# Second attention: a third scan buffer, the queries' rotary sum on VectorE, and the low half of the outputs on TensorE and ScalarE

## The diff under test

In the passes with a scan beside them, VectorE makes the queries' rotary sum itself: the sine part into its buffer, the cosine part in place in PSUM, then the sum of both; the keys stay as they were. The buffer of the queries' cosine part becomes a part of a third buffer for scan units, so that GpSimd adds the product of unit i - 3 before it makes the input of unit i. TensorE subtracts the high half of an output from bank 7 with a matmul by minus the identity, and ScalarE writes the rest as the low half; VectorE's subtraction goes away there. In the last pass, without a scan, the engines keep their parts.

```diff
@@ -185,6 +185,7 @@
 
 
 NUNIT = NU * DS
+POOL_ROPE = (1,)
 SCAN_BESIDE = [[]] + [list(range(NU * _s, NU * (_s + 1))) for _s in range(DS)]
 _n = NUNIT
 assert _n == NUNIT
...
@@ -301,10 +302,11 @@
         vp, at = carve(at, [2, T, D])
         qr, at = carve(at, [2, 2, S])
         rp0 = at
-        rp, at = carve(at, [2, S])
+        rp1, at = carve(at, [S])
         rtmp, at = carve(at, [S])
+        rp = (carve(at, [S])[0], rp1)
+        bx2, at = carve(at, [NE, S])
         pt, at = carve(at, [PT_COLS])
-        at += S
         op0 = at
         op, at = carve(at, [2, G2, S], BF16)
...
-        mem_later = ScanMem(dl, du, bx, da, bb, cb, PS[:, 5], qf, qres, on, rec)
+        mem_later = ScanMem(dl, du, (bx[:, 0], bx[:, 1], bx2), da, bb, cb, PS[:, 5], qf, qres, on, rec)
         ht_f = ht[:].rearrange("p q k n -> p (q k n)").bitcast(F32).rearrange("p (i k n) -> p i k n", i=2, k=2)
-        mem_first = ScanMem(carve(at_hm, [EC, S])[0], carve(at_gf, [EC, S])[0], carve(0, [2, NE, S])[0],
+        mem_first = ScanMem(carve(at_hm, [EC, S])[0], carve(at_gf, [EC, S])[0],
+                            (carve(0, [NE, S])[0], carve(NE * S, [NE, S])[0]),
                             hid[:].rearrange("p (i j) n -> p i j n", i=2), carve(at_on, [2, S])[0],
                             carve(at_on + 2 * S, [S])[0], PS[:, 7], carve(onp0, [2, S])[0],
                             carve(onp0 + 2 * S, [2, S])[0], ht_f[:, 0], ht_f[:, 1])
...
@@ -444,6 +447,9 @@
 
             mine = list(range(NCH_ALONE)) if alone else list(range(NCH_ALONE, NCH)) if first else []
             fxt = ht if alone or first else htx
+            nbx = len(mem.bx)
+            by_pool = POOL_ROPE if scan_beside else (0, 1)
+            by_dve = [w for w in range(2) if w not in by_pool]
             spa = spa_alone if alone else spa_later
 
 
...
@@ -783,7 +789,10 @@
 
                     def scores(h):
 
-                        pe.wait_ge(s_["rope_f"], 2 * (h + 1))
+                        if by_pool:
+                            pe.wait_ge(s_["rope_f"], len(by_pool) * (h + 1))
+                        for w in by_dve:
+                            pe.wait_ge(s_["a_free"], a_pos["qk", h, w] + 1)
                         for u in range(2):
                             bank_b()
                             for j in range(2):
...
@@ -808,6 +817,12 @@
                                                         pt[:, at + P * kt:at + S], start=kt == 0,
                                                         stop=kt == TURNS[-1][-1])
                         last.then_inc(s_["o_full"], 1)
+
+                    def subtract_hi(h):
+
+                        pe.wait_ge(s_["o_hi"], h + 1)
+                        nc.tensor.matmul(PS[:, 7], negb, op_at(h // G2)[:, 0, h % G2], start=False, stop=True,
+                                         skip_group_check=True).then_inc(s_["o_rest"], 1)
 
                     def project_out(g, t):
                         n = CHUNK_AT["wo", g]
...
@@ -925,6 +940,8 @@
                                 project_out(*wos[1])
                             elif ahead:
                                 project_qk(s + 1, 0 if wos else 1)
+                            if s >= 3 and scan_beside:
+                                subtract_hi(s - 3)
                             if turning:
                                 turn(s - 2, 2)
                             for w in range(2 - len(wos), 2 if ahead else 0):
...
@@ -1399,6 +1416,10 @@
                                                      bias=col("bv2", h)).then_inc(s_["o_hi"], 1)
                             if 2 <= s < H2 + 2:
                                 turn_out(s - 2, 2)
+                            if s >= 3 and scan_beside:
+                                act.wait_ge(s_["o_rest"], h + 1)
+                                nc.scalar.activation(op_at(h // G2)[:, 1, h % G2], PS[:, 7], ACT.Identity,
+                                                     bias=col("bv2", h)).then_inc(s_["o_lo"], 1)
                             if joined and s == STEPS - 2:
                                 inv_root(lnx, STATS_X)
                             if joined and s == STEPS - 1:
...
                         for i in units:
                             s, u = divmod(i, NU)
-                            if i >= 2:
-                                add_product(i - 2)
+                            if i >= nbx:
+                                add_product(i - nbx)
                             pool.wait_ge(s_[f"b_in{s % 2}"], 16 * (s // 2 + 1))
-                            if i >= 2:
-                                pool.wait_ge(s_["y_acc"], i - 1)
+                            if i >= nbx:
+                                pool.wait_ge(s_["y_acc"], i - nbx + 1)
                             nc.gpsimd.tensor_tensor(
-                                mem.bx[:, i % 2], mem.du[:, NE * u:NE * (u + 1)],
+                                mem.bx[i % nbx], mem.du[:, NE * u:NE * (u + 1)],
                                 mem.bb[:, s % 2].unsqueeze(1).to_broadcast([P, NE, S]),
                                 ALU.mult).then_inc(s_["bx_done"], 1)
 
...
@@ -1648,21 +1669,21 @@
                         for s in range(STEPS):
                             if s:
                                 inputs(scans[s])
-                            for w in range(2 if s < H2 else 0):
-
-                                pool.wait_ge(s_["rope_in"], 2 * s + w + 1)
+                            for i, w in enumerate(by_pool if s < H2 else ()):
+
+                                pool.wait_ge(s_["rope_in"], len(by_pool) * s + i + 1)
                                 pool.wait_ge(s_["a_free"], a_pos["qk", s, w] + 1)
                                 if s >= 2:
                                     pool.wait_ge(s_["b_full"], 2 * (s - 1))
-                                nc.gpsimd.tensor_tensor(halves(qr[:, s % 2, w]), halves(rp[:, w]), rother[w],
+                                nc.gpsimd.tensor_tensor(halves(qr[:, s % 2, w]), halves(rp[w]), rother[w],
                                                         ALU.add).then_inc(s_["rope_f"], 1)
                             if s == 0:
                                 if scan_beside:
                                     pool.wait_ge(s_["du_done"], EC)
                                 inputs(scans[s])
                         if scan_beside:
-                            add_product(NUNIT - 2)
-                            add_product(NUNIT - 1)
+                            for i in range(NUNIT - nbx, NUNIT):
+                                add_product(i)
                         pool.wait_ge(s_["ln_rows"], ROWS_MOE)
                         if between:
                             ones()
...
@@ -1836,17 +1857,27 @@
 
 
                         src = full_a()
-                        if s:
-                            dve.wait_ge(s_["rope_f"], 2 * (s - 1) + w + 1)
+                        if s and w in by_pool:
+                            dve.wait_ge(s_["rope_f"], len(by_pool) * (s - 1) + by_pool.index(w) + 1)
                         bias = col("bk2" if w else "bq2", s)
-                        nc.vector.scalar_tensor_tensor(rp[:, w], src, bias, ropet[:, 0], ALU.add,
-                                                       ALU.mult).then_inc(*own.one())
                         half = P // 2
+                        if w in by_pool:
+                            nc.vector.scalar_tensor_tensor(rp[w], src, bias, ropet[:, 0], ALU.add,
+                                                           ALU.mult).then_inc(*own.one())
                         for a, z in ((0, half), (half, 0)):
-                            sem = Af.one() if z == 0 else (s_["rope_in"], 1)
+                            sem = own.one() if w in by_dve else Af.one() if z == 0 else (s_["rope_in"], 1)
                             nc.vector.scalar_tensor_tensor(
                                 rother[w][a:a + half], halves(src)[z:z + half], bias[z:z + half],
                                 halves(ropet[:, 1])[z:z + half], ALU.add, ALU.mult).then_inc(*sem)
+                        if w in by_dve:
+                            dve.wait_ge(*own.now())
+                            nc.vector.scalar_tensor_tensor(src, src, bias, ropet[:, 0], ALU.add,
+                                                           ALU.mult).then_inc(*own.one())
+                            dve.wait_ge(*own.now())
+                            if s >= 2:
+                                dve.wait_ge(s_["b_full"], 2 * (s - 1))
+                            nc.vector.tensor_tensor(halves(qr[:, s % 2, w]), halves(src), rother[w],
+                                                    ALU.add).then_inc(*Af.one())
 
                     def out_lo(h):
 
...
@@ -1989,7 +2020,7 @@
                                 inverse_sums(s - 1)
                             if len(wos) > 1:
                                 add_out(*wos[1])
-                            if 3 <= s < STEPS - 1:
```

(18 more changed lines are left out.)

## The program it belongs to

```
# rotary attention ("second attention"), per head, HD = 128
q = h @ wq + bq ; k = h @ wk + bk ; v = h @ wv + bv
q = q * cos + rotate_half(q) * sin            # the same for k
probs = softmax(causal(q @ k.T / sqrt(HD)))
out = (probs @ v) ; return out @ wo + bo
# state space scan, 512 channels, 16 states
state = state * dA + (d_t * u_t)[..., None] * B_t[:, None, :]
y_t = einsum('ben,bn->be', state, C_t)
```

## Baseline

| what | before |
|---|---|
| median of 3 runs, us | 2718.55 |
| profiled execution, us | 2718.42 |
| its span, us | 2716.6 |
| granted TensorE clock, mean | 0.898 |
| TensorE busy, us | 2243.1 (83%) |
| VectorE busy, us | 1844.1 (68%) |
| ScalarE busy, us | 1301.6 (48%) |
| GpSimd busy, us | 1229.2 (45%) |
| GpSimd rotary sum L1657, 128x512, shortest and median, us | 1.258, 1.274 |
| VectorE cosine part L1842, mean, us | 0.748 |
| VectorE low half of the outputs L1854, mean, us | 0.736 |
| ScalarE high half of the outputs L1398, mean, us | 0.690 |
| bf16 matmul of 512 columns, from one start to the next, us | 0.22 |

### Profiler output for the unedited kernel

The page is one execution under the profiler, slowest core; times in us unless marked ns, Lnnn a source line. Parts: engine busy times, 40 slices in busy tenths (PEclk is TensorE's granted clock), DMA queues, the critical chain, the costliest instruction groups (busy, mean ns, idle before and its releaser), DMA issues. The chain is left out here.

```text
span 2716.6 us, 28388 instructions
## 1 busy us (share of the span) xinstructions
PE 2243.1 (83%) x9928; PEld 1002.8 (37%) x9928; DVE 1844.1 (68%) x2565; ACT 1301.6 (48%) x2221; POOL 1229.2 (45%) x596
## 2 busy tenths in 40 slices
PE   3567566889978888889977888889978889799989
PEld 1221112445543223444543223444544223455544
DVE  5678885899964654898974663899974663644431
ACT  5455454565542554555542455555543355243431
POOL 2677871798831011598733011499753011211121
PEclk7777777899988899899987899899987999899989
DMA  5676422422223112322215102322215002211111
GB/s 200 176 219 215 159 71 59 147 82 94 90 56 79 44 30 65 133 81 90 93 41 97 40 12 82 112 88 89 89 44 118 32 13 82 83 58 62 62 59 62
DMA packets 74365, 238.47 MB, mean 88 GB/s; under 512 B 10912, under 2 KB 27808, under 8 KB 55024
## 3 DMA queue, kind: packets, MB, share of 16 engines
q1 hardware_dynamic: 48880, 152.76, 18.7%
q10 hardware_dynamic: 25344, 83.90, 9.5%
HBM read 190.35 MB, written 41.68 MB: 85 GB/s over the span
## 5 line engine op out<-in xcount | busy, mean ns | idle before, releaser
L2116 DVE TENSOR_REDUCE nm<-PS 128x1 f32<-128x512 f32 x512 | 333.3, 682 | 205.2 <-PE PS L1010 203.8
L1604 POOL TENSOR_TENSOR ys<-ys,region 128x1024 f32<-128x1024 f32 x128 | 340.7, 2662 | 109.3 <-DVE region L1825 109.3
L1615 POOL TENSOR_TENSOR region<-region 128x1024 f32<-128x1024 f32 x128 | 365.3, 2856 | 49.8 <-DMA region<-xd_d 20.3
L1498 ACT ACTIVATE region<-PS 128x1024 f32<-128x1024 f32 x256 | 258.1, 1022 | 239.5 <-PE PS L1021 234.8
L413 PE MATMUL PS<-ht,pair 128*128 128x512 bf16 x768 | 303.0, 394 | 77.9 <-ACT region L1295 23.4
L1657 POOL TENSOR_TENSOR region<-region 128x512 f32<-128x512 f32 x128 | 225.5, 1776 | 197.9 <-DVE region L1847 197.9
L1821 DVE TENSOR_TENSOR_SCAN region<-region 128x1024 f32<-128x1024 f32 x96 | 306.0, 3187 | 0.0
L415 PE MATMUL PS<-ht,pair 128*128 128x512 bf16 x768 | 302.6, 394 | 0.0
L414 PE MATMUL PS<-ht,pair 128*128 128x512 bf16 x768 | 302.4, 394 | 0.0
L1010 PE MATMUL PS<-region 96*128 96x512 bf16 x512 | 216.4, 430 | 85.0 <-DVE nm L2116 82.5
L1021 PE MATMUL PS<-region 99*128 99x512 bf16 x512 | 206.1, 423 | 38.8 <-ACT region L1498 37.0
(11 more groups left out here) (225 smaller groups left out, 4213.5 us busy)
## 6 DMA issues: line engine op xcount, KB each, us to landing
pair<-pair_d SPq DMA_DIRECT2D x96, 1024.0 KB, 5.2
region<-xd_d ACTq DMA_DIRECT2D x128, 256.0 KB, 3.4
pair<-chunks ACTq DMA_DIRECT2D x24, 1024.0 KB, 7.6
pair_d<-pair ACTq DMA_DIRECT2D x24, 1024.0 KB, 4.8
region<-stk_d SPq DMA_DIRECT2D x120, 128.0 KB, 5.8
stk_d<-region SPq DMA_DIRECT2D x20, 384.0 KB, 3.2
xt<-x SPq DMA_DIRECT2D x4, 1024.0 KB, 6.3
x_d<-xt SPq DMA_DIRECT2D x4, 1024.0 KB, 4.4
```

What stands on the lines that cost most here:

```text
L1498: nc.scalar.activation(pt1[:, n % 2, q - 1:q + 1], src, ACT.Exp, scale=SCALE1).then_inc(*Bf.one())
L1604: nc.gpsimd.tensor_tensor(y, y, mem.bx[:, i % 2], ALU.add).then_inc(s_["y_acc"], 1)
L1615: nc.gpsimd.tensor_tensor(mem.bx[:, i % 2], mem.du[:, NE * u:NE * (u + 1)], mem.bb[:, s % 2].unsqueeze(1).to_broadcast([P, NE, S]), ALU.mu ...
L2116: nc.vector.tensor_reduce(nm1[:, c % 2, i:i + 1], src, AX.X, ALU.max, negate=True).then_inc(*Af.one())
```

## On the chip

The edit cost 0.51% of the run time.

The changed kernel takes 2730.70 us (median of 7 runs, 2724.98 to 2733.85) where the kernel before takes 2716.28 us (median of 7 runs, 2712.01 to 2720.87). The ratio is 1.0051, with a 95% interval of 1.0037 to 1.0065: it is slower, by about 14 us or 0.5%. The profiled execution took 2729.82 us, with a span of 2728.0 us against 2716.6. The mean granted clock of TensorE was 0.901, against 0.898 before, so it does not explain the difference.

The account below looks back on a forecast made before the run. VectorE with GpSimd was taken to bound the early and last steps, TensorE the nine or so between; 19 us less in the former and 7 us more in the latter made 12 us less: 2706 us, 8 times in 10 between 2686 and 2724.

Parts of the forecast that it names:

- What bounds the stretch: Steps with scans beside the second attention: VectorE with GpSimd set the early and last ones, TensorE the nine or so between.
- Scans and GpSimd's operations exclude each other, and VectorE loses 2.1 us of a step: In VectorE-bound steps of 16.05 us, scans wait for GpSimd's operations, holding VectorE about 2.1 us a step.
- The third buffer and the lighter GpSimd give 1.0 us of the 2.1 back: In VectorE-bound steps, GpSimd loses a 1.27 us add and runs ahead, so 1.0 of 2.1 us held comes back.
- 19 us less in 8 steps of three passes: Early and last steps: a net gain of 0.8 us a step, times 8 steps and 3 passes.
- VectorE's own work: 0.2 us more a step: VectorE gains an add of 0.68 us and about 0.3 of drains, loses a subtraction of 0.74: 0.2 us more.
- TensorE's new matmul and its wait cost 7 us: TensorE-bound steps: one 0.22 us matmul, waiting for ScalarE's high half, costs 0.25 us, times 9 and 3.
- ScalarE's extra work is hidden: ScalarE's extra 0.7 us costs nothing, as ScalarE is busy only 44.55 of 80 us.

## Looking back

### Why the prediction was wrong

The forecast was 2706 us, 12 us less than before; it came to 2730.7, slower and outside the range of 2686 to 2724.

**The main cause is the third scan buffer.** With it taken out of the changed kernel, and everything else left, the kernel takes 2684.8 us, 46 us less; with all three buffers in use, but each addition of GpSimd waiting for one product more, as two buffers would make it, 2691.9 us, 39 us less; and with three buffers in rotation but the additions two units behind instead of three, 2683.3 us, 47 us less. So it is neither the memory of the buffer nor, since the second of these kernels keeps it, the order of GpSimd's operations, but that GpSimd may run ahead.

Some words for what follows: a step runs from one reciprocal of VectorE to the next, a pass has 15 of them, and the early ones are the first six; the first scan of a step is the one behind the row maxima, the second the one behind the reciprocal. The third buffer let GpSimd add older products, so that it hardly ever waited for a scan. Its only regular wait became the one for the keys' sine part, which VectorE makes shortly before the first scan of a step. From there GpSimd made its rotary sum and started an addition 0.27 us ahead of that scan, and so in each of the early steps of all three passes; the scan took 4.23 us instead of 2.26, and from the second step on the GpSimd operation that had queued behind the scan held the other one to 3.04. With two buffers GpSimd waits for the products instead. Its addition starts 0.08 us behind the second scan, which takes 2.26 us, and the first scan meets only the rest of an operation that GpSimd started 1.1 us ahead of it, and takes 3.42: the step lasts 15.13 us instead of 16.72. The waits of GpSimd from 1110 to 1400 us, which hold the second of the three passes, show the exchange. In the changed kernel:

```profile
POOL region L1678 <- DVE region L1869: 40.1, 16, 5.9
POOL ys L1625 <- DVE region L1846: 10.5, 3, 3.5
```

and with two buffers:

```profile
POOL ys L1625 <- DVE region L1846: 45.2, 18, 3.8
POOL region L1678 <- DVE region L1869: 6.0, 2, 5.3
```

(waiting line <- line waited for: us in total, times, longest; L1678 is GpSimd's rotary sum, L1869 the sine part, L1625 GpSimd's addition, L1846 the product.) GpSimd waits 50.6 us for these two in one kernel and 51.2 in the other; what it waits for decides where its next operation starts. In the kernel before it did not wait in the early steps at all: the time to spare, and with it the choice of where it is spent, came with the change.

The six early steps are 26 of the 42 us by which the three passes of the changed kernel are longer than with two buffers. The rest lies in the nine later steps, where the scans are held as well: in the second pass their 18 scans took 66.0 us in the changed kernel, 54.4 with two buffers and 53.6 in the kernel before.

Point by point:

- *What bounds the stretch.* The forecast said VectorE with GpSimd in the early and last steps, and TensorE between. Right in the main for the kernel before: in an early step VectorE was idle for 0.3 us and GpSimd never waited, and in six of the nine later steps of the second pass TensorE had no gap of more than 0.2 us in all. In the changed kernel VectorE is busy 78.67 of 80 us in the middle stretch as well, where it had 71.13, because the scans there are held longer.
- *Scans and GpSimd's operations exclude each other, and VectorE loses 2.1 us of a step.* Right: 2.18 us by the two scans of the step (2.54 and 4.16 us, against two free ones of 2.26; the forecast took a scan of 2.31 us for undisturbed, into which a GpSimd operation ran for 0.16 us). The Trainium skill, SBUF — State Buffer, section "Who interferes with whom", says that a VectorE instruction with two inputs in SBUF contends with a GpSimd instruction that reads SBUF. It calls the port pair that the two share an exclusive lock. The trace agrees with both: the scan issued at 1201.83 waited for the addition that ran until 1203.91, while the product with one input in PSUM always took 1.22 us, also with GpSimd at work.
- *The third buffer and the lighter GpSimd give 1.0 us of the 2.1 back.* This is the step that failed. The forecast itself said that an addition could be in flight when a scan is issued, and counted on a gain without asking where in the step the additions would fall. The hold grew, from 2.18 to 2.75 us a step (3.04 and 4.23 us, less 4.52). It is the third buffer that turned the gain into a loss: with two buffers and the rest of the change the hold is 1.16 us (3.42 and 2.26, less 4.52), and so the 1.0 us does come back, from the lighter GpSimd and the low half moved away. The two engines lock into one pattern and repeat it. The six early steps took 100.2 us instead of 96.0, so that in place of 19 us less in 8 steps of three passes there were 12.5 us more in 6.
- *VectorE's own work: 0.2 us more a step.* The net was 0.10. The new work needs 0.74 us where the forecast had 0.98: 0.60 for the add from its start to that of the next instruction, and 0.14 for all waits between dependent operations, which the forecast had put at 0.3. The subtraction had needed 0.64, not 0.74. But the two do not stand in the same place. The subtraction stood ahead of a scan that was held anyway; with the low half alone moved away, that scan took 3.18 us instead of 2.54 and the early step stayed at 16.06.
- *TensorE's new matmul and its wait cost 7 us.* Too much, and it left out the gain. The matmul costs about what the forecast said, but only in the steps that TensorE alone sets: with the rotary sum on VectorE and two buffers, the steps in which TensorE has no gap went from 16.21 to 16.43 and from 18.15 to 18.36 us when the low half moved to TensorE, with one matmul more. Such steps are four in a pass, 2.6 us in all. The wait was real too: in the second pass TensorE waited 5.1 us for the high half in the changed kernel, all of it outside these steps. Against this the move takes VectorE's waits for ScalarE's high half away, five in the second pass of the kernel before, 5.2 us together. As a whole the part pays: the kernel with the low half on TensorE and ScalarE, and nothing else of the change, took 2695.3 us, 21 us less than before, with nine later steps of 148.3 us a pass against 149.0, 151.4 and 151.4.
- *ScalarE's extra work is hidden.* Nearly: ScalarE was busy 1325.6 us, 24 more, and the kernel with this work alone was faster. But behind the 16th reciprocal of the second pass TensorE waited 2.1 us for low halves that ScalarE wrote.
- *Not in the forecast: a gain where the passes end.* All that lies outside the 15 steps of each pass took 1463.7 us before and 1451.2 in the changed kernel, the part ahead of the first pass left out. The three kernels with the low half on VectorE have 1460 to 1464 us there, the five with it on TensorE and ScalarE 1445 to 1453. The kernel before shows one reason: behind the 16th reciprocal of the second pass TensorE waited 3.4 us, in two waits, for VectorE's low half before it could compute the values of the next head, and VectorE had come to the last of these low halves only at 1398.50, behind the normalisation of the next sequence. With the low half moved away, and nothing else of the change, VectorE began this normalisation 7.8 us behind the 16th reciprocal instead of 11.6, and TensorE's waits for the low half fell to 2.1 us, now for ScalarE. How much of the gain this makes was not tested by itself.

The parts alone, beside 2716.4 us before: the low half 21 us less (2695.3), the rotary sum 7 us less (2709.3), both with two buffers 32 us less (2684.8), and all three parts 14 us more. The parts work on each other through the same hold: with the rotary sum on VectorE and two buffers, VectorE's subtraction puts the second scan just behind GpSimd's addition, and the step lasts 16.31 us; without it the scan is issued 0.08 us ahead of the addition, and the step lasts 15.13. What stays open is how much of the shorter ends of the passes, some 12 us, belongs to which instruction. The third buffer was tried only with the rotary sum on VectorE: there it costs 46 us, and 51 with the low half left on VectorE (2760.7 against 2709.3 us).

### What to carry to other kernels

Where two engines exclude each other by turns, ask of each operation that must not meet the other engine's: what did its engine wait for last? More buffers remove the wait that kept the two in step, and can put in its place one that makes them collide in every round. Read the order of starts of both engines over one period ahead of any sum of busy times, for here the hold came back in every round and was not a matter of chance. A short instruction ahead of the one that is held may be free, or cost nearly twice its length (1.17 us for 0.64 here), by the side of the collision on which it puts the other.

### What the runs showed of the hardware

A longer wait made the kernel faster: one constant in the wait of an engine that has time to spare took it from 2730.7 to 2691.9 us. And the collision is as regular as a clock: in the changed kernel the first early step took 15.9 us and the next four 16.71 to 16.73 in each of the three passes, with scans of 3.04 or 3.05 and 4.22 to 4.24 us (from the second step on).
